# Sorting the first expert layer by expert too, and adding the returned rows two tiles at a time after ScalarE has weighed them

## What was changed

L0f takes the path of L3f: rows kept in DRAM, slots planned, 40 tiles gathered, computed and scattered. Instead of two matmuls and Silu, a tile has one up matmul; VectorE adds the expert's row of b1 (loaded to all partitions), the hidden tile is transposed, and ScalarE applies Gelu on the way out of PSUM; b2 comes by one more matmul. In both layers the two largest are found by maxima in place of the full ranking, the comparisons that build the plan's matrices take bf16 operands, the plan's constants are made at the layer's start and not in L3a, and at the end ScalarE multiplies the returned rows by their weights in place, and VectorE adds two tiles at a time. In L0f the tails of all batches come after that.

```diff
+SORTED = ["L0f", "L3f"]
...
-        y_back = W["wB"][:, :].rearrange("p (k n d) -> p k n d", k=2, d=D)
+        first_row = W["wA"][:, 8192:12288]
+
+        def y_back(layer, k):
+            return (oT if k else xT(layer)).rearrange("p (n d) -> p n d", d=D)
+
+        def y_bank(layer, z):
+            return psM[z % 2][:, 128:256] if layer == "L3f" else set_of(z)[0][:, 0:128]
+
...
+            def bring_back(layer):
+                for i in range(4):
+                    sp.wait_ge(s_sent[i], 16 * ((z0(layer) + SLOTS) // 4))
+                y_view = d["ys_" + layer][0:CHOSEN, :].rearrange("(k n p) d -> p k n d", k=2, p=P)
+                for b in range(B):
+                    for k in range(2):
+                        sp.dma_start(y_back(layer, k)[:, T * b:T * b + T, :], y_view[:, k, T * b:T * b + T, :]).then_inc(s_back[b], 16)
+
...
+                g.tensor_copy(iota_b, whole)
                 then(g.tensor_copy(iota, whole))
...
                     fetch(z)
                 for z in range(SLOTS):
-                    pool.wait_ge(s_tile_y, z + 1)
-                    g.indirect_dma_start(d["ys"], bass.IndirectOffsetOnAxis(row_to[:, z:z + 1].bitcast(U32), 0),
+                    pool.wait_ge(s_tile_y, base + z + 1)
+                    g.indirect_dma_start(d["ys_" + layer], bass.IndirectOffsetOnAxis(row_to[:, z:z + 1].bitcast(U32), 0),
                                          y_sb[:, z % 4, :], None).then_inc(s_sent[z % 4], 16)
...
+                        all_done(pool, layer)
                         ready_plan()
-                    for b in range(B):
-                        inverse_root()
-                else:
-                    carry_rows()
+                        carry_rows(layer)
+                    if layer != "L3f":
+                        for b in range(B):
...
+            def chosen_experts(layer):
+
+                base = z0(layer)
                 for z in range(-2, SLOTS + 2):
                     if z + 2 < SLOTS:
...
-                    if 0 <= z < SLOTS:
-                        act.wait_ge(s_tile_up, z + 1)
+                    if 0 <= z < SLOTS and layer == "L3f":
+                        act.wait_ge(s_tile_up, base + z + 1)
                         if z >= 2:
-                            act.wait_ge(s_tile_mid, z - 1)
+                            act.wait_ge(s_tile_mid, base + z - 1)
                         a_.activation(gate_s[:, z % 2, :], set_of(z)[0][:, :], ACT.Silu).then_inc(s_tile_silu, 1)
                     if 1 <= z <= SLOTS:
-                        act.wait_ge(s_tile_turn, z)
+                        act.wait_ge(s_tile_turn, base + z)
                         if z >= 3:
-                            act.wait_ge(s_tile_down, z - 2)
-                        copy(midT[:, (z - 1) % 2, :], psO[(z - 1) % 2][:, :]).then_inc(s_tile_midT, 1)
+                            act.wait_ge(s_tile_down, base + z - 2)
+                        a_.activation(midT[:, (z - 1) % 2, :], psO[(z - 1) % 2][:, :],
+                                      ACT.Copy if layer == "L3f" else ACT.Gelu).then_inc(s_tile_midT, 1)
+
+            def weigh_back(layer):
+
+                nth = SORTED.index(layer)
+                if layer == "L0f":
+                    act.wait_ge(s_weights, 1)
+                for b in range(B):
+                    act.wait_ge(s_back[b], 32 * (nth + 1))
+                    for k in range(2):
+                        for n in range(T * b, T * b + T):
+                            share_k = sk_e[:, n, k:k + 1] if layer == "L3f" else give[:, k, n:n + 1]
+                            y = y_back(layer, k)[:, n, :]
+                            ins = a_.activation(y, y, ACT.Copy, scale=share_k)
+                    ins.then_inc(s_weighed, 1)
+                    if b:
+                        moves(layer, b * len(FFN[layer]["chunks"]) + 3)
...
+                        if layer == "L0f":
+                            a_.activation(give[:, 1, :], give[:, 0, :], ACT.Exp).then_inc(s_routing_exp, 1)
+                        else:
+                            a_.activation(wexp[:, :, 0:16], lg[:, :, 0:16], ACT.Sigmoid).then_inc(s_routing_exp, 1)
...
+                        weigh_back(layer)
+                        moves(layer, B * len(FFN[layer]["chunks"]) + 3)
                         continue
...
                 def gate_up(z):
-                    pe.wait_ge(s_tile_xT, z + 1)
+                    pe.wait_ge(s_tile_xT, base + z + 1)
                     if z >= 2:
-                        pe.wait_ge(s_tile_mid, z - 1)
-                    mm(set_of(z)[0][:, :], gotT[:, z % 2, :], expert_cols("gate", z, 0, 512), start=True, stop=True)
+                        pe.wait_ge(s_tile_mid, base + z - 1)
+                    if layer == "L3f":
+                        mm(set_of(z)[0][:, :], gotT[:, z % 2, :], expert_cols("gate", z, 0, 512), start=True, stop=True)
                     mm(set_of(z)[1][:, :], gotT[:, z % 2, :], expert_cols("up", z, 0, 512), start=True, stop=True).then_inc(s_tile_up, 1)
...
                 def down(z):
-                    pe.wait_ge(s_tile_midT, z + 1)
+                    o = y_bank(layer, z)
+                    pe.wait_ge(s_tile_midT, base + z + 1)
                     if z >= 2:
-                        pe.wait_ge(s_tile_y, z - 1)
+                        pe.wait_ge(s_tile_y, base + z - 1)
                     for c in range(4):
-                        ins = mm(psM[z % 2][:, 128:256], midT[:, z % 2, P * c:P * c + P], expert_cols("down", z, P * c, P),
-                                 start=c == 0, stop=c == 3)
+                        ins = mm(o, midT[:, z % 2, P * c:P * c + P], expert_cols("down", z, P * c, P),
+                                 start=c == 0, stop=c == 3 and layer == "L3f")
+                    if layer == "L0f":
+                        ins = mm(o, onesb[:, :], bias_parts[:, bass.ds(part_of[z] * P + ROWS["L0f_b2"], P)], start=False, stop=True)
                     ins.then_inc(s_tile_down, 1)
...
                 ts(tile_i, slot_i, 7, None, ALU.logical_shift_right)
                 link(ts(place_i, slot_i, P - 1, None, ALU.bitwise_and))
-                v.tensor_copy(tile_f, tile_i).then_inc(s_rt_dve, 1)
-                v.tensor_copy(place_f, place_i).then_inc(s_rt_dve, 1)
-                dve.wait_ge(s_rt_dve, 4)
+                v.tensor_copy(tile_b, tile_i).then_inc(s_rt_dve, 1)
+                v.tensor_copy(place_b, place_i).then_inc(s_rt_dve, 1)
+                dve.wait_ge(s_rt_dve, 7 * nth + 4)
                 hot = tile_hot[:, :, 0:40]
-                link(tt(hot, iota[:, 0:40].unsqueeze(1).broadcast_to([P, 32, 40]),
-                        tile_f.unsqueeze(2).broadcast_to([P, 32, 40]), ALU.is_equal))
+                link(tt(hot, iota_b[:, 0:40].unsqueeze(1).broadcast_to([P, 32, 40]),
+                        tile_b.unsqueeze(2).broadcast_to([P, 32, 40]), ALU.is_equal))
                 ts(tile_hot[:, :, 40:80], hot, row_id, None, ALU.mult)
-                tt(hot, hot, iota[:, 1:33].unsqueeze(2).broadcast_to([P, 32, 40]), ALU.mult)
+                tt(hot, hot, iota_b[:, 1:33].unsqueeze(2).broadcast_to([P, 32, 40]), ALU.mult)
                 for i in range(2):
                     js = slice(16 * i, 16 * i + 16)
-                    tt(place_hot[:, js, :], iota.unsqueeze(1).broadcast_to([P, 16, P]),
-                       place_f[:, js].unsqueeze(2).broadcast_to([P, 16, P]), ALU.is_equal).then_inc(s_rt_dve, 1)
+                    tt(place_hot[:, js, :], iota_b.unsqueeze(1).broadcast_to([P, 16, P]),
+                       place_b[:, js].unsqueeze(2).broadcast_to([P, 16, P]), ALU.is_equal).then_inc(s_rt_dve, 1)
                 full_grid = grid[:, :].rearrange("p (s e) -> p s e", e=8)
...
+            def chosen_experts(layer):
+
+                nth, base = SORTED.index(layer), z0(layer)
+                if layer == "L0f":
+                    dve.wait_ge(s_load["b1"], 16)
+                    word = [dve.value_load(words[0:1, k:k + 1]) for k in range(5)]
                 for z in range(SLOTS + 3):
                     if z < SLOTS:
-                        dve.wait_ge(s_tile_silu, z + 1)
+                        if layer == "L3f":
+                            dve.wait_ge(s_tile_silu, z + 1)
+                            other = gate_s[:, z % 2, :]
+                        else:
+                            dve.wait_ge(s_tile_up, base + z + 1)
+                            part = (word[z // 8] >> (3 * (z % 8))) & 7
+                            other = first_row[:, bass.ds(part * 512, 512)]
                         if z >= 2:
-                            dve.wait_ge(s_tile_turn, z - 1)
-                        tt(mid[:, z % 2, :], gate_s[:, z % 2, :], set_of(z)[1][:, :], ALU.mult).then_inc(s_tile_mid, 1)
+                            dve.wait_ge(s_tile_turn, base + z - 1)
+                        tt(mid[:, z % 2, :], set_of(z)[1][:, :], other, ALU.mult if layer == "L3f" else ALU.add).then_inc(s_tile_mid, 1)
```

(172 more changed lines are left out.)

69 lines of the change are left out of this document (35 added, 34 removed).

## The computation

```python
def _L0_ffn_ref(x, gate_w, gate_b, w1, b1, w2, b2):
    gates = xf @ gate_w.T + gate_b
    weights, indices = jax.lax.top_k(gates, TOP_K)            # TOP_K = 2
    weights = jax.nn.softmax(weights, axis=-1)
    for e in range(NUM_EXPERTS):                               # 8
        w_e = jnp.sum(weights * (indices == e), axis=-1, keepdims=True)
        h = jax.nn.gelu(xf @ w1[e] + b1[e], approximate=False)
        out = out + w_e * (h @ w2[e] + b2[e])

def _L3_ffn_ref(...):       # pi: 20 rounds of row and column normalization of the gate's logits
    y = jnp.einsum('enf,edf->end', jax.nn.silu(g) * u, W_down)
    for k in range(TOP_K):
        out = out + y[top_idx[:, k], n_ar] * pi[:, k:k + 1]

x = x + _L0_ffn_ref(_layernorm(x, axis=-1), ...)               # third of 12 layers
x = x + _L3_ffn_ref(_layernorm(x, axis=-1), ...)               # the last layer
```

## Baseline

| | value |
|---|---|
| median of three runs | 2711.51 us |
| profiled execution | 2715.63 us |
| its span in the trace | 2713.5 us |
| busy: TensorE, VectorE, ScalarE, GpSimd | 87%, 58%, 48%, 26% |
| mean granted TensorE clock | 0.926 of full speed |
| L0f, first sum on the logits to the last weighted sum | 639.66 to 890.15 us |
| L3f, first gather to the first rows brought back | 2557.03 to 2698.95 us |

### Profiler output for the unedited kernel

The page is one execution under the profiler, slowest core; times in us unless marked ns, Lnnn a source line. Parts: engine busy times, 40 slices in busy tenths (PEclk is TensorE's granted clock), DMA queues, the critical chain, the costliest instruction groups (busy, mean ns, idle before and its releaser), DMA issues. The chain is left out here.

```text
span 2713.5 us, 50015 instructions
## 1 busy us (share of the span) xinstructions
PE 2368.8 (87%) x17161; PEld 1838.7 (68%) x17161; DVE 1573.3 (58%) x4299; ACT 1291.7 (48%) x3702; POOL 710.5 (26%) x1354
## 2 busy tenths in 40 slices
PE   5998899998999699799899799979985899994397
PEld 4666577777999577688777566658863577773264
DVE  3777566663222456577566577758866566664523
ACT  2776456553444356322477477722221456551132
POOL 2110345330000033233211166610000233331164
PEclk8999899998999999899999899979986899996598
DMA  5000000000000100000000000000020000000012
GB/s 171 1 1 1 1 1 1 1 1 30 1 1 1 53 1 1 1 1 1 28 2 2 1 1 2 2 1 1 1 94 0 1 3 5 5 3 4 8 41 77
DMA packets 19083, 37.85 MB, mean 14 GB/s; under 512 B 3105, under 2 KB 13809, under 8 KB 17713
## 3 DMA queue, kind: packets, MB, share of 16 engines
q1 hardware_dynamic: 16276, 29.40, 3.2%
q0 software_dynamic: 2560, 5.25, 0.6%
HBM read 29.92 MB, written 4.75 MB: 13 GB/s over the span
## 5 line engine op out<-in xcount | busy, mean ns | idle before, releaser
L712 POOL TENSOR_SCALAR prob<-prob,share 128x256 f32<-128x256 f32 x640 | 294.4, 479 | 486.3 <-DVE share L2075 486.3
L924 ACT ACTIVATE prob<-psS,peak 128x256 f32<-128x256 f32 x640 | 294.8, 472 | 247.6 <-DVE peak L2051 247.6
L640 POOL TENSOR_TENSOR rstd<-ve,mhalf 128x2 f32<-128x2 f32 x104 | 72.4, 696 | 950.6 <-DVE ve L1713 950.6
L1136 PEld LDWEIGHTS psT<-ident,prob 128*128 128x128 f32 x2048 | 229.7, 144 | 91.0 <-issue 79.0
L1136 PE MATMUL psT<-ident,prob 128*128 128x128 f32 x2048 | 287.6, 285 | 0.7 <-ACT probT L829 0.6
L2051 DVE TENSOR_REDUCE peak<-psS 128x2 f32<-128x512 f32 x320 | 206.2, 686 | 129.9 <-PE psS L1275 129.9
L1443 PE MATMUL psO<-wA,hT 128*128 128x128 f32 x1600 | 222.8, 281 | 19.9 <-DVE hT L2192 8.8
L1443 PEld LDWEIGHTS psO<-wA,hT 128*128 128x128 f32 x1600 | 213.8, 193 | 38.7 <-issue 14.2
L2210 DVE SCALAR_TENSOR_TENSOR x<-psO,wexp,x 128x128 f32<-128x128 f32 x384 | 116.6, 345 | 193.2 <-PE psO L1140 191.9
L1275 PE MATMUL psS<-qz 64*128 64x256 f32 x1280 | 182.0, 403 | 9.0 <-ACT prob L924 9.0
L1303 PE MATMUL psO<-probT,kv 128*64 128x256 f32 x1280 | 173.4, 392 | 5.7 <-DVE probT L2082 5.7
(11 more groups left out here) (422 smaller groups left out, 5332.5 us busy)
## 6 DMA issues: line engine op xcount, KB each, us to landing
wA<-in_L0f_up SPq DMA_DIRECT2D x1, 2048.0 KB, 17.2
wA<-in_L0f_down SPq DMA_DIRECT2D x1, 2048.0 KB, 21.4
wA<-in_L3f_gate SPq DMA_DIRECT2D x1, 2048.0 KB, 7.5
wA<-in_L3f_up SPq DMA_DIRECT2D x1, 2048.0 KB, 12.0
wA<-in_L3f_down SPq DMA_DIRECT2D x1, 2048.0 KB, 16.4
wB<-ys SPq DMA_DIRECT2D x16, 128.0 KB, 2.4
wB<-in_L1f_w SPq DMA_DIRECT2D x3, 512.0 KB, 4.5
wA<-in_L2f_gate SPq DMA_DIRECT2D x1, 1152.0 KB, 5.1
```

The lines of the kernel that those rows point to most:

```text
L712: ins = g_.tensor_scalar(z, z, share[:, 2 * (g % 2) + i, t:t + 1], 1.0, ALU.mult, ALU.mult)
L924: ins = a_.activation(prob[:, 2 * (g % 2) + i, 256 * t:256 * t + 256], psS[i][:, 256 * t:256 * t + 256], ACT.Exp, bias=peak[:, i, t:t + 1] ...
L1136: return nc.tensor.transpose(out_, in_, ident[:, :])
```

## A guess before measuring

TensorE bounds the old dense stretch. New stretch: 21 + 113 + 34.5 = 168.5 us for 250.5 us, 82 us less; with perhaps 5 us from the last layer, 2711.5 - 87 = 2624.5 us, say 2625, range 2603 to 2656.

## On the chip

Faster: a run takes 3.0% less time than it did.

The changed kernel takes 2629.4 us, median of four runs (2627.89 to 2631.05), against 2710.72 us for four runs of the kernel before on the same chip: a ratio of 0.9697 with a 95% interval of 0.968 to 0.9714, so 3% faster. The profiled execution of the changed kernel took 2627.89 us, with a span of 2626.1 us.

What follows compares the result with a forecast made beforehand.

Steps and rivals of the forecast that it cites:

- The plan: First layer, before the first gather: 17.0 us as in the last layer, plus 6, less 2, so 21 us with TensorE idle.
- the two largest: First layer, finding each token's two largest router values: 6 us added to the plan's 17.0 us.
- the 2 us taken off for bf16: First layer's plan: bf16 operands in its comparisons were to save 2 us.
- The tile loop: First layer's 40 sorted tiles: 141.9 us in the last layer, less gate matmuls at 1.1 us a tile: 106 us.
- The floor: First layer's tile loop: GpSimd needs 2.54 us a tile for a scatter and a gather, so 113 us is taken.
- The ending: First layer after the last tile: eight tails at 4 us, 32 us, plus 2.5 us for first rows: 34.5 us.
- The prediction's old stretch: Old dense first layer, from the router's logits to the last weighted sum: 250.5 us, bounded by TensorE.
- The ring: First layer's tails: add, variance, root and centring, 3.1 us; with transposes and ScalarE's weighing in the same ring, 4 us each.
- the last layer, 5 us by the prediction: Last expert layer: the shorter ranking and bf16 comparisons together give perhaps 5 us.
- The new ending: Last layer's end, with ScalarE weighing the returned rows: expected to gain nothing.
- The rival: Tile loop: each tile waits for its gather, activation and scatter, over 4.9 us; loop 200, kernel about 2715 us; slower 0.02.

## Review

### Why the prediction was right

**The main cause is the work that sorting takes from TensorE in the first expert layer.** The kernel went from 2710.72 to 2629.4 us, 81.3 us less, and the prediction said 2625 us, from 2603 to 2656. With the first layer left dense and all the rest of the change kept, the kernel took 2710.89 us against 2711.77 us, a ratio of 0.9996 (0.9987 to 1.0006): the rest gives no difference clear of the noise. In the traces the stretch from the first layer's logits to the next layer's first matmul shrank from 254.1 to 170.0 us, and TensorE's busy time in it from 245.4 to 111.4 us.

**What was taken out was read rightly.** TensorE was busy for 245.4 of 254.1 us, at a granted clock of 0.98: taking its work away had to shorten the stretch, until something else bounds it. A dense pass of 128 rows through one expert had cost 3.73 / 2 = 1.87 us: the weighted sums of one expert and the next, for 256 rows, stood 887.54 - 883.81 = 3.73 us apart before.

```profile
883.81 0.61 DVE L2210 SCALAR_TENSOR_TENSOR x<-psO,wexp,x 128x128 f32<-128x128 f32 x2 [3.12 <-PE psO L1140]
887.54 0.61 DVE L2210 SCALAR_TENSOR_TENSOR x<-psO,wexp,x 128x128 f32<-128x128 f32 x2 [3.12 <-PE psO L1140]
```

A sorted tile costs about 2.5 us. The gain is in the number, 40 for 128, not in a cheaper tile.

**What was put in, term by term.** The plan was taken at 21 us and took 22.4 us: 17.0 us from its first matmul to the first gather, as in the last layer before, and 5.4 us ahead of that for the two largest, taken at 6 us; the 2 us taken off for bf16 did not come, see below. The tile loop was taken at 106 us, from the last layer's loop less its gate matmul, and raised to 113 us for a floor at GpSimd's price of 1.27 us for each scatter and each gather; it took 112.4 us. How the floor makes 113 us isn't written out: 40 tiles at 2.54 us are 101.6 us, so some 11 us stand for start and landing. In the trace GpSimd's gathers and scatters with the gaps between them make 99.6 us, its waits for VectorE's copies 11.4 us, and the rows came back 1.35 us after its end. The floor was the right reading, though a weaker limit than stated: with half of the gathers left out the loop fell to 109.2 us and not to 106 us. The ending was taken at 34.5 us, with 4 us for each of eight tails; it took 35.2 us, at 3.94 us a tail.

**Part of the closeness is luck.** The prediction's old stretch, 250.5 us, ends with the last weighted sum, while its new one holds all eight tails; the old last tail, 3.6 us more to the next layer's first matmul, was not counted. With it the saving would have been put at 86 us, not 82 us; 84.1 us were measured in the traces. The error offset one of the other sign in the last layer, see below.

**Why a tail costs 4 us.** The prediction put ScalarE's weighing and TensorE's transposes into one ring, a circle of steps in which each waits for the one before and a batch's first for an earlier batch's last, with add, variance, root and centring, which it took at 3.1 us. The ring is there, but with other steps: ScalarE weighed the rows of the next batch only after copying the transposed rows of the batch before, which waited for VectorE's centring, which stood behind VectorE's add of the rows weighed before. A turn is 1.29 us from weighing to add, 0.92 us to the centring, 0.75 us to the transposes, 0.70 us to the copy and 0.28 us to the next weighing, 3.94 us. Variance and root are not in it: they run beside the copy and the weighing, and the root is long done when the next centring starts right behind its add.

```profile
784.93 0.69 POOL L667 TENSOR_TENSOR rstd<-ve,mhalf 128x2 f32<-128x2 f32 x1 [3.24 <-DVE ve L1779]
...
787.31 0.60 DVE L1786 TENSOR_SCALAR xn<-x,mv,rstd 128x128 f32<-128x128 f32 x2
```

So the 4 us came out right from partly wrong steps. With nothing changed but that ScalarE weighs one batch further ahead, a tail took 2.49 us and the kernel 2622.11 us; with the weighing given back to VectorE it took 2.68 us and the kernel 2622.54 us. In this layer, and in this order, moving the weighing to ScalarE therefore cost about 7 us; in the better order it cost nothing, and gained nothing measurable over VectorE's weighing.

**The term that was mis-sized is the last layer, 5 us by the prediction, 2.3 us in the changed kernel's trace** (ranking -3.0 us, loop -0.6 us, ending +1.3 us), and 1.5 us in the trace of the kernel with the first layer left dense. The bf16 comparisons saved nothing in either layer. The two kinds took 1.49 and 2.25 us (4.49 us for two) with float32 operands, here in the last layer before:

```profile
2545.03 1.49 DVE L1830 TENSOR_TENSOR kv<-wL1x 128x1280 bf16<-128x1280 f32 x1
...
2548.43 4.49 DVE L1836 TENSOR_TENSOR oT<-wL1x 128x2048 bf16<-128x2048 f32 x2
```

They take the same with bf16 operands:

```profile
2456.91 1.49 DVE L1898 TENSOR_TENSOR kv<-prob 128x1280 bf16<-128x1280 bf16 x1
...
2460.31 4.49 DVE L1904 TENSOR_TENSOR oT<-prob 128x2048 bf16<-128x2048 bf16 x2
```

The Trainium skill, in VectorE: DVE Perf Modes, section "What auto-detection actually checks", asks for 16-bit tensors with a step of plus or minus one, in all operands, before two operands are read at the doubled rate. The trace agrees: one operand here is repeated along the last dimension, and the operation took 1.49 us before and after; no run tried an operand that was written out. The new ending, expected to cost nothing, took 15.9 us where the old one took 14.6 us. With VectorE weighing again it took 15.3 us, which is hardly outside the 15.4 to 15.9 us of the endings with the weighing on ScalarE; what makes the new ending longer is not shown.

**The rival did not come.** It had each tile wait in turn for its own gather, activation and scatter, at over 4.9 us. A tile took 2.50 us on average, between TensorE's shortest spacing of 2.36 us and GpSimd's 2.56 us for a gather and a scatter. That the six gathers in flight and TensorE's order of several tiles at once kept it there fits the trace, but no run took them away.

### What to carry to other kernels

Price a sorted expert layer as three stretches: the plan and the ending, in which TensorE idles (here 22.4 and 35.2 us), and tiles at the pace of whatever serves them slowest, which here is GpSimd's issue of a gather and a scatter, with TensorE close behind. Work moved to an idle engine is not free if it lands in a ring: read how long one turn takes from one operation to its next occurrence, and compare it with the busy time of the busiest engine in it. Here a turn of 3.94 us against 2.49 us in the other order told that the order was to blame, and the order alone gave the difference back. But look first whether the move can gain anything: with VectorE weighing a turn took 2.68 us, and the kernel was as fast as with ScalarE's weighing in its best order (2622.54 and 2622.11 us).

### What the hardware showed that was not expected

An indirect DMA of 128 rows keeps GpSimd for 0.97 to 0.99 us and 0.30 us more until it starts the next, so a gather and a scatter take 2.56 us a tile, slightly more than the 2.36 us in which TensorE can do all transposes and matmuls of a tile. That time does not hold the whole transfer: the last scatter ran from 770.20 to 771.17 us, and SyncE, which waits for its rows to land, began to bring them back at 772.52 us. The Trainium skill, in Perfetto Trace Analysis, section "DMA Instruction — SWDGE (GPSIMD)", says that such an instruction ends in the profile when the descriptors are written, not when the data has moved. By that statement, the trace agrees: GpSimd is free 1.35 us before the rows are fetched back.

TensorE's granted clock was 0.50 in the plan and in the ending, so 1.2 GHz, and 0.97 in the loop between them. The loop began at the low clock, 0.50 from 660 to 665 us, and had 0.80 in the next 5 us and 1.00 after 670 us. The up matmul of the first tile took 2.00 us, that of the third 1.02 us:

```profile
664.42 2.00 PE L1556 MATMUL psS<-wA,kv 128*128 x2
...
668.12 1.02 PE L1556 MATMUL psS<-wA,kv 128*128 x2
```

The start differs from profile to profile: with the weighing on VectorE the clock was 0.50 up to 670 us, and the first tile's result was copied 12.9 us after the first gather, where it was 11.7 us in the changed kernel. That is 1.2 of the 2.2 us between their loops of 114.6 and 112.4 us.
